# Feed-forward inputs made in the stage before, kept on chip for all batches, and the result stored in eight transfers

**Profile.** One profiled execution on the slowest core, in us unless ns is written; L12 is line 12 of the kernel. 1 busy time (PEld: TensorE's weight loads), 2 busy tenths in 40 slices (PEclk: granted clock), 3 DMA queues, 4 the chain that ended last, 5 costly groups with the idle time before them and its releaser, 6 DMA issues. The chain is left out here.

```text
span 1445.0 us, 21862 instructions
## 1 busy us (share of the span) xinstructions
PE 1263.8 (87%) x5882; PEld 791.8 (55%) x5882; DVE 967.2 (67%) x2784; ACT 709.1 (49%) x1817; POOL 296.8 (21%) x343
## 2 busy tenths in 40 slices
PE   4999999799999999999999599999966668876665
PEld 3666665455555555555555366666545555654554
DVE  5566675567676767777776456666577865668884
ACT  3444444366666666666666244444444423444442
POOL 1000001112121212112111000000156541126663
PEclk8999999899999999999999899999968889997877
DMA  8222221000000000000000022222100000000002
GB/s 226 80 72 86 78 81 44 1 1 1 1 1 2 1 2 1 0 0 1 1 1 1 28 79 71 88 80 76 50 1 0 0 0 1 1 1 1 0 1 58
DMA packets 32403, 44.08 MB, mean 31 GB/s; under 512 B 3944, under 2 KB 14384, under 8 KB 32304
## 3 DMA queue, kind: packets, MB, share of 16 engines
q1 hardware_dynamic: 32304, 42.97, 9.8%
HBM read 40.60 MB, written 2.36 MB: 30 GB/s over the span
## 5 line engine op out<-in xcount | busy, mean ns | idle before, releaser
L1142 ACT ACTIVATE arena<-bank,nmax 128x512 f32<-128x512 f32 (+3 forms) x512 | 264.5, 530 | 195.0 <-DVE nmax L1038 195.0
L1038 DVE CUSTOM_DVE_ANT_0 bank<-bank,mask_kq 128x512 f32<-128x512 f32 (+3 forms) x512 | 238.7, 518 | 145.6 <-PE bank L918 145.3
L686 ACT ACTIVATE hbuf<-tbuf 128x512 f32<-128x512 f32 x256 | 161.2, 632 | 249.8 <-DVE tbuf L584 246.9
L584 DVE SCALAR_TENSOR_TENSOR tbuf<-bank,wb 128x512 f32<-128x512 f32 x256 | 175.2, 690 | 158.4 <-PE bank L790 142.6
L797 PE MATMUL bank<-hbuf,downT 128*128 128x512 f32 x512 | 262.6, 596 | 10.7 <-ACT hbuf L686 10.7
L788 PE MATMUL bank<-yT_hi,upT_hi 128*128 128x512 f32 x256 | 184.2, 720 | 1.7 <-DVE woT_lo L358 1.7
L918 PE MATMUL bank<-q,k 64*128 64x512 f32 (+3 forms) x1024 | 174.6, 459 | 11.2 <-DVE k L1030 7.1
L1201 POOL TENSOR_TENSOR vscaled<-arena,rinv 128x512 f32<-128x512 f32 x64 | 66.9, 1045 | 435.2 <-DVE rinv L1049 435.2
L927 PE MATMUL bank<-arena,vscaled 128*64 128x512 f32 (+3 forms) x1024 | 152.0, 439 | 0.3 <-issue 0.3
L918 PEld LDWEIGHTS bank<-q,k 64*128 64x128 f32 x1024 | 91.1, 187 | 95.4 <-ACT arena L1142 47.0
L427 POOL TENSOR_SCALAR rstd_pow<-mv 128x4 f32<-128x4 f32 x48 | 16.2, 338 | 547.5 <-DVE mv L394 545.6
(11 more groups left out here) (180 smaller groups left out, 2183.2 us busy)
## 6 DMA issues: line engine op xcount, KB each, us to landing
wb<-w_scratch SPq DMA_DIRECT2D x128, 256.0 KB, 3.1
out_dram<-x_res SPq DMA_DIRECT2D x1, 2048.0 KB, 8.7
arena<-in_L_attn_W_qkv_dram SPq DMA_DIRECT2D x3, 512.0 KB, 8.9
arena<-in_L_ffn_w_down_dram SPq DMA_DIRECT2D x1, 1024.0 KB, 7.5
arena<-in_L_attn_W_o_dram SPq DMA_DIRECT2D x1, 512.0 KB, 7.0
x_res<-in_L_attn_x_dram SPq DMA_DIRECT2D x1, 256.0 KB, 2.9
w_scratch<-wT SPq DMA_DIRECT2D x16, 16.0 KB, 1.4
arena<-in_L_ffn_w_down_dram SPq DMA_DIRECT2D x1, 176.0 KB, 3.3
```

Of the source, the lines that this page charges most:

```text
L584: nc.vector.scalar_tensor_tensor(tbuf[g % 3][:, :], bank[g % 3][:, :], 0.0, wb[g // CPE % WBR][:, :], ALU.max, ALU.mult).then_inc(s["t"], 1)
L686: nc.scalar.activation(hbuf[g % 3][:, :], tbuf[g % 3][:, :], ACT.Square).then_inc(s["h"], 1)
L1038: nc.vector.tensor_tensor_reduce(bank[c % 4][:, 0:w], bank[c % 4][:, 0:w], mask_kq[:, 0:w], -1.0, FAR, ALU.add, ALU.min, nmax[g % 2][:, m: ...
L1142: nc.scalar.activation(prob[g % 2][:, h, ROWS[kt]:ROWS[kt + 1]], bank[c % 4][:, 0:S - kt * P], ACT.Exp, scale=-1.0, bias=nmax[g % 2][:, m: ...
```

**Old kernel.**

| | before |
|---|---|
| median of 3 runs, us | 1450.83 |
| profiled execution, us | 1447.57 |
| its span, us | 1445.0 |
| mean granted PE clock | 0.937 |
| PE, PEld busy, us | 1263.8, 791.8 |
| DVE, ACT, POOL busy, us | 967.2, 709.1, 296.8 |
| first and last gate matmul of ffn0 and ffn1 together | 1046.6 and 1418.3 |

**Reference program.**

```python
def fp4_quant_dequant(x):            # blocks of 16 features
    scale = maximum(max(abs(xb)) / 6.0, 1e-12)
    return GRID[searchsorted(MID, abs(xb / scale))] * sign(xb) * scale

def fp4_linear(x, w):
    return einsum('bsk,nk->bsn', fp4_quant_dequant(x), fp4_quant_dequant(w))

def L1_ffn(x):                       # hidden size 352
    h = silu(fp4_linear(x, w_gate)) * fp4_linear(x, w_up)
    return fp4_linear(h, w_down)

x = x + 0.5 * L0_ffn(layernorm(x))   # moe0: 8 experts, top 2, hidden 256
x = x + L0_attn(layernorm(x))        # attn0: 16 heads of 64
x = x + 0.5 * L0_ffn(layernorm(x))   # moe1
x = x + 0.5 * L1_ffn(layernorm(x))   # ffn0
x = x + L1_attn(layernorm(x))        # attn1: one head of 128, causal
x = x + 0.5 * L1_ffn(layernorm(x))   # ffn1, the same weights as ffn0
```

**Patch.** In both ffn stages eight buffers hold the transposed quantised inputs of all batches, where there were two. The stage before an ffn stage (moe1, attn1) makes them as soon as it has finished a batch: a plan of steps per batch is dealt over its own steps, and the stage before is unrolled in full instead of looped. What comes too late for that stage is made in the first units of the ffn stage: batch 7 for ffn0 (batch 6 lacks only its transposes), batch 7 and the quantisation and transposes of batch 6 for ffn1 (batch 5 lacks only its transposes). The ffn stages are unrolled too, and ffn0 no longer waits for moe1 to be done as a whole before its first gate matmul. In attn1 the layernorm of the next batch moves from DVE to POOL as two wide operations and starts one tile earlier, and the copy of K moves from DVE to ACT. ffn0 makes the first layernorm of attn1 on POOL. The result is stored in eight transfers, each when its batch is finished.

```diff
+        f_xT = [carve(S) for _ in range(NB)]
...
-        f_xT = [carve(S), sb("f_xT1", [P, S])[:, :]]
...
+        def ln_norm_pool(pool, s, T, n):
+            pool.wait_ge(s["rstd"], T.of(1, n + 1))
+            pool.wait_ge(s["yT"], T.of(1, n))
+            wide = [P, TPB, D]
+            xs = x[:, T.tile(n):T.tile(n) + TPB, :]
+            nc.gpsimd.tensor_tensor(yn[:, :, :], xs, mv[:, :, 0:1].broadcast_to(wide), ALU.subtract).then_inc(s["nch"], 1)
+            pool.wait_ge(s["nch"], T.of(1, n + 1))
+            by = rstd[:, :].rearrange("p (t a) -> p t a", a=1).broadcast_to(wide)
+            nc.gpsimd.tensor_tensor(yn[:, :, :], yn[:, :, :], by, ALU.mult).then_inc(s["yn"], TPB)
...
+        def a_bn(dve, q, b, updated, count):
+            s, B = q[0], q[1] + b
+            dve.wait_ge(updated, count)
+            for t in range(TPB):
+                nc.vector.bn_stats(f_st6[:, t, :], x[:, b * TPB + t, :]).then_inc(s["dch"], 1)
+        def a_aggr(dve, q, b):
+            s, B = q[0], q[1] + b
+            for t in range(TPB):
+                dve.wait_ge(s["dch"], TPB * B + t + 1)
+                if t == 0:
+                    dve.wait_ge(s["rstd"], B)
+                nc.vector.bn_aggr(f_mv[:, t, :], f_st6[:, t, :]).then_inc(s["stat"], 1)
+        def a_rstd(pool, q, b):
+            s, B = q[0], q[1] + b
+            pool.wait_ge(s["stat"], TPB * (B + 1))
+            pool.wait_ge(s["yn"], TPB * B)
+            nc.gpsimd.tensor_scalar(f_pow[:, :], f_mv[:, :, 1], LN_EPS, None, ALU.add).then_inc(s["pch"], 1)
+            pool.wait_ge(s["pch"], XLINKS * B + 1)
+            nc.gpsimd.tensor_tensor(f_rstd[:, :], f_pow[:, :], minus_half[:, :], ALU.pow).then_inc(s["pch"], 1)
+            pool.wait_ge(s["pch"], XLINKS * B + 2)
+            nc.gpsimd.tensor_tensor(f_shift[:, :], f_mv[:, :, 0], f_rstd[:, :], ALU.mult).then_inc(s["pch"], 1)
+            pool.wait_ge(s["pch"], XLINKS * B + 3)
+            nc.gpsimd.tensor_tensor(f_shift[:, :], f_shift[:, :], minus_one[:, :], ALU.mult).then_inc(s["rstd"], 1)
+        def a_norm(act, q, b, tiles):
+            s, B = q[0], q[1] + b
+            if tiles[0] == 0:
+                act.wait_ge(s["rstd"], B + 1)
+                act.wait_ge(s["xq"], before((XSTEPS - 1) * (B - 1) + X_ACT, True))
+            for t in tiles:
+                nc.scalar.activation(f_yn[:, t, :], x[:, b * TPB + t, :], ACT.Identity, scale=f_rstd[:, t:t + 1],
+                                     bias=f_shift[:, t:t + 1]).then_inc(s["yn"], 1)
+        def a_step(eng, q, b, *ks):
+            s, B = q[0], q[1] + b
+            for k in ks:
+                if k:
+                    eng.wait_ge(s["xq"], (XSTEPS - 1) * B + k)
+                else:
+                    eng.wait_ge(s["yn"], TPB * (B + 1))
+                    eng.wait_ge(s["xf"], B)
+                if k == XSTEPS - 1:
+                    eng.wait_ge(s["yT"], B)
+                x_steps()[k]().then_inc(s["xf" if k == XSTEPS - 1 else "xq"], 1)
+        def a_transpose(pe, q, b, o):
+            s, B = q[0], q[1] + b
+            pe.wait_ge(s["xf"], B + 1)
+            pe.wait_ge(s["xT"], B)
+            for t in range(TPB):
+                last = nc.tensor.transpose(o[:, t * P:(t + 1) * P], f_x[:, t * P:(t + 1) * P], ident[:, :])
+            last.then_inc(s["yT"], 1)
+        def a_copy(act, q, b, o):
+            s, B = q[0], q[1] + b
+            act.wait_ge(s["yT"], B + 1)
+            nc.scalar.activation(f_xT[b], o[:, :], ACT.Copy).then_inc(s["xT"], 1)
...
+        def moe_prepared(name, T, g):
+            if not ahead(name):
+                return []
+            at = [(2 * T.i + n, g - o) for n, o in ((-2, -CH), (-1, 0), (0, CH))]
+            return [(b, k) for b, k in at if b >= 0 and 0 <= k < 2 * CH]
...
+                    for b, k in prepared(T, g):
+                        if k == 5:
+                            a_bn(dve, fed(name), b, s["acc"], Turn(0, 2, base).of(1, b + 1))
+                        if k == 6:
+                            a_aggr(dve, fed(name), b)
+                        if k == 11:
+                            a_step(dve, fed(name), b, 0)
+                        if k == 12:
+                            a_step(dve, fed(name), b, 1, 2, 3)
+                        if k == 14:
+                            a_step(dve, fed(name), b, 6)
+                        if k == 15:
+                            a_step(dve, fed(name), b, 7)
...
-            steps(dve, 2, body, base)
+            steps(dve, 2, body, base, unroll=ahead(name))
...
+                    for b, k in moe_prepared(name, T, g):
+                        if k == 9:
+                            a_norm(act, fed(name), b, (0, 1))
+                        if k == 10:
+                            a_norm(act, fed(name), b, (2, 3))
+                        if k == 13:
+                            a_step(act, fed(name), b, X_ACT)
+                        if k == CH + 5:
+                            a_copy(act, fed(name), b, bank[5])
...
+                        if k == CH + 5:
+                            a_transpose(pe, fed(name), b, bank[5])
...
+        def ffn_late(name):
+            tail = {0: ("bn",), 1: ("norm",), 3: ("steps",), 4: ("v", "mag"), 5: ("t",), 6: ("q",), 7: ("T",)}
+            plan = [(u, k, NB - 1) for u, ks in tail.items() for k in ks]
+            if feeder(name).startswith("moe"):
+                return plan + [(2, "T", NB - 2)]
+            mid = {0: ("steps",), 1: ("v", "mag"), 2: ("t",), 3: ("q",), 5: ("T",)}
+            shifted = {u + (2 if u else 0): ks for u, ks in tail.items()}
+            plan = [(u, k, NB - 1) for u, ks in shifted.items() for k in ks]
+            return [(2, "T", NB - 3)] + [(u, k, NB - 2) for u, ks in mid.items() for k in ks] + plan
...
+            for u in range(NU + 3):
+                late(u)
+                if u < NU:
+                    product(T, u)
+                    h_step(T, u, 1)
+                if 0 <= u - 1 < NU:
+                    h_step(T, u - 1, 7)
+                if u < NU:
+                    h_step(T, u, 2)
+                    h_step(T, u, 3)
+                    h_step(T, u, 4)
+                if 0 <= u - 1 < NU:
+                    h_step(T, u - 1, 8)
+                if 0 <= u - 3 < NU:
+                    add_out(T, u - 3)
+                if u == NU - 5 and following(name):
+                    dve.wait_ge(s["acc"], T.at(JF, UPB))
+                    ln_stats(dve, *following(name)[0:2], 0, TPB)
...
+            if feeder(name).startswith("moe"):
+                host, host_base = M[feeder(name)]
+                pe.wait_ge(host["t"], Turn(NPAIR, 2, host_base).at(G, 0))
+                pe.wait_ge(host["oT"], Turn(NPAIR, 2, host_base).at(2, 0))
+                pe.wait_ge(host["wT"], Turn(NPAIR, 2, host_base).at(2, 0))
+                moved = min(b for _, k, b in ffn_late(name) if k == "T")
+                pe.wait_ge(s["xT"], q[1] + moved)
+            else:
+                pe.wait_ge(after(name), 1)
+            for u in range(NU + 3):
+                if u < NU:
+                    gate_up(T, u)
+                if 0 <= u - 2 < NU:
+                    transpose_h(T, u - 2)
+                if u == 3 and feeder(name).startswith("moe"):
+                    pe.wait_ge(host["acc"], Turn(NPAIR, 2, host_base).of(1, 0))
+                if 0 <= u - 3 < NU:
+                    down(T, u - 3)
+                for at, k, b in ffn_late(name):
+                    if at == u and k == "T":
+                        a_transpose(pe, q, b, bank[7])
...
+        def attn1_prepared(T, j):
+            if not ahead("attn1"):
+                return []
+            at = [(c, J1 * T.i + j - 7 - TPB * c) for c in range(NB)]
+            return [(c, k) for c, k in at if 0 <= k < 12]
...
+                                a_transpose(pe, fed("attn1"), b, bank[7])
...
+                    for b, k in attn1_prepared(T, j):
+                        if k == 1:
+                            a_bn(dve, fed("attn1"), b, s["acc"], TPB * (b + 1))
+                            a_aggr(dve, fed("attn1"), b)
+                        if k == 6:
+                            a_step(dve, fed("attn1"), b, 0, 1, 2, 3)
+                        if k == 8:
+                            a_step(dve, fed("attn1"), b, 6, 7)
                     if j < J1:
-                        if qt == TPB - 1 and not last:
+                        if qt == 2 and J1 * T.i + j < (NB - 2) * TPB:
                             ln_stats(dve, s, T, n + 1, TPB)
-                        if j == TPB and last:
-                            next_stats(dve, "attn1", s, T, s["acc"], TPB)
-                        if j == TPB + 3 and last:
-                            next_norm_vector(dve, "attn1", s, T)
-                    if last and j in (J1 - 1, J1 + 1):
-                        next_quantise(dve, "attn1", {J1 - 1: (0, 1, 2, 3), J1 + 1: (6, 7)}[j])
-                    if j < J1:
-                        if not (last and n == 2):
```

(187 more changed lines are left out.)

184 lines of the change are left out of this document (58 added, 126 removed), and 2 rows, old and new, of the table kinds.

**Predicted.** DVE and PE's in-order queue were taken to bound the two feed-forward stages. Gains of 68 us there, 10 at their starts and 6 at the store, less 12 in moe1 and attn1, gave 72 us, hence 1379 us (range 1352 to 1408).

**Outcome.** New time over old: 0.9468, so faster.

The changed kernel takes 1372.59 us (median of 4 runs, 1371.46 to 1376.2) against 1450.36 us before (median of 4 runs): a ratio of 0.9468 (95% interval 0.945 to 0.9486), 77.8 us less.

A forecast was written before the change was run, and what follows sets the result against it.

The forecast's parts named there:

- That DVE and the in-order queue of PE share the limit in these stages: In both feed-forward stages, DVE and PE's in-order queue together bound a batch of 17.1 us, in halves of 9.9 and 7.2.
- 16 units of 8.6 us falling to 6.0 in each stage: In ffn0 and ffn1, each unit saves 2.6 us without input work: 41 us per stage, 83 us for both.
- 10 us at the starts: At the starts of the feed-forward stages, ready inputs remove some waiting: about 10 us together, an estimate.
- 15 us for the inputs still made in the stages: In ffn0 and ffn1, nearly three of sixteen inputs are still made inside, at about 5 us each, giving back 15 us.
- That the hidden quantisation sets the unit once the input is gone: In the feed-forward stages, the chain of the hidden quantisation remains as the limit of a unit, estimated at 6.0 us.
- The store, about 6 us: At the kernel's end, only one batch's store stays behind the last addition, saving about 6 us of 8.7.
- 1 us per set of transposes in moe1, 7 us: In moe1, bound by PE, seven added sets of transposes cost about 1 us each; DVE can take the rest.
- 5 us lost in attn1: In attn1, some 5 us of added DVE work per batch fills DVE, less work moved off it; 5 us lost.
- The slower course that was named: In attn1 and moe1, in-order queues wait 10 us per batch, ffn units stay near 8: about 1462 us; chance of slower 0.02.

**Why the prediction was right, and which of its terms were off.**

The kernel became 77.8 us faster, and **the main cause is that the input work of the feed-forward stages no longer stands inside their units.** The proof is the kernel before with that work left out inside ffn0 and ffn1 and nothing moved (the transposes and copies of the inputs stayed): it took 1381.56 us against 1448.84, 67.3 us less, and its two stages lasted 227.5 us together, as the changed kernel's do (227.6, before 292.6). Other candidates are small: unrolling the loops alone gave 1.6 us, and the eight stores shortened the tail by 6.4.

- **That DVE and the in-order queue of PE share the limit in these stages: right for PE's queue, argued for DVE.** When PE transposed a constant instead of waiting for the quantised input, and the input work of the other engines stayed, the kernel gained 17.7 us of the 67.3. The rest came only when the work itself went. That took work off DVE, POOL and ACT together, so DVE's part alone is not shown; its busy share (228.9 of 273.5 us in the two stages with PE's wait gone) speaks for it.
- **The granted clock, which the prediction left out.** It rose from 0.76 and 0.80 to 0.89 and 0.90 in the two stages. The same 640 gate, up and down matmuls were busy for 173.5 us before and 151.3 after; these 22.2 us are an estimate of the most that the clock gave by itself out of the 65.0, if all of them had been waited for. No run separated it.
- **16 units of 8.6 us falling to 6.0 in each stage, less 15 us for inputs still made there, so 68 us, and 10 us at the starts: right in kind, too large by 13 us.** The two stages lost 65.0 us. A unit is counted from one SiLU to the next. The 8.6 was read from the middle of ffn1, where every unit carries input work. The first input of a stage was ready before it began, and the last batch makes none, so the average was 8.1 us over the 15 steps from first to last SiLU (8.4 and 8.3 over the seven whole batches alone). The 6.0 was close, but by luck in part: the row cited for it is the start of one POOL multiplication and gives no length. The units of the changed kernel average 6.2 with the late inputs in them. From the first SiLU to the last ffn0 saves 28.0 us (121.5 less 93.5) and ffn1 27.2 (120.3 less 93.0). From the first gate matmul to the first SiLU ffn0 saves 3.5 us and ffn1 0.6, where 10 were foreseen; behind the last SiLU ffn0 saves 5.1 and ffn1 0.5.
- **15 us for the inputs still made in the stages: twice too much.** With all input work left out of the changed kernel ffn0 got no shorter (112.1 us against 112.0) and ffn1 7.1 us shorter (108.5 against 115.6), so they cost about 7. Before that deduction 93 us were foreseen for the two stages, and 72.0 came off (292.6 less 220.6).
- **That the hidden quantisation sets the unit once the input is gone: by the trace it is half of the loop.** In ffn1 the products of two units of a batch started 8.73 us apart, and the next one 4.38 us later. In the longer half POOL's last multiplication releases PE's transposes, PE's queue then runs the down matmuls and the next gate and up, and DVE waited 2.96 us for the up matmul. That half ran at a granted clock of 0.72 (1338.4 to 1344.5 us). One batch later, at 1.00 (1351.5 to 1356.1 us), it lasted 7.06 us: the down matmuls took 1.50 us instead of 2.21, the gate matmuls 1.35 instead of 2.35.
- **The store, about 6 us: right.** The tail behind the last addition went from 9.2 to 2.8 us, and is 9.2 again with the one store put back.
- **1 us per set of transposes in moe1, 7 us: too high.** moe1 grew by 1.7 us; leaving all input work out of the changed kernel gave back 3.0. PE was busy 219.58 us of 224.30, 2.7 more than before; DVE took another 19 us of work there and PE stood idle no longer for it (4.7 us, before 5.7).
- **5 us lost in attn1: the step that failed.** attn1 did not get longer (96.0 us, before 96.6), and not because the input work is free there. Without any input work the changed kernel's attn1 lasts 82.8 us, so that work costs 13.2 us in it, the largest part of what all input work still costs (1372.59 less 1353.47, 19.1 us). What hid it is that attn1, apart from it, became 13.8 us shorter than before (82.8 against 96.6). Normalisation on POOL and the copy of K on ACT are part of that: put back on DVE, they made attn1 100.3 us, 4.3 longer. The rest of the 13.8 (statistics a tile earlier, the first input of ffn1 no longer made at attn1's very end, a clock of 1.00 instead of 0.98) was not run by itself.
- **Where the 13.2 us sit, as the traces show it.** PE is busy 4.8 us longer with the input work (81.21 against 76.39, with 20 more transposes and a clock of 0.96 instead of 1.00), and idle 8.4 us longer. It waited 8.5 us for DVE's additions to x, against 0.8 without the input work, and 3.6 us for the layernorm that POOL now makes, against none; for ACT's copies it waited less (0.9 against 3.6). The additions stand behind input steps in DVE's queue, though DVE is busy only 65.7 of 96.0 us. The layernorm stands behind the input's last multiplication, for which POOL's queue waited 19.5 us for DVE. Before, PE waited 9.3 us for the additions and 6.0 for the layernorm, then made by DVE. No run took one of these waits away alone.

The total of 1379 us was 6 us high, inside the range, and it came that close by two errors that cancel: a gain of the ffn stages too large by 13 us and a cost in moe1 and attn1 too large by 11 (12 foreseen, 1.1 measured). Between the profiled spans 70.8 us were gained where 72 were summed; the medians lie 77.8 apart since the profiled run of the changed kernel was its slowest and that of the kernel before (1447.57 us) was faster than its four timed ones (1449.76 to 1451.01). The slower course that was named, in-order queues making DVE's and PE's work in attn1 and moe1 wait by 10 us per batch while the units stay near 8, for 1462 us, did not come: the units fell to 6.2, and the input work cost 3.0 us in moe1 and 13.2 in attn1 for all batches together. Its 1462 does not follow from the numbers beside it.

One part of the gain was in no term of the sum. In ffn1 before, the 704 wide DVE step L283, which reads two operands from SBUF, took 0.88 us with POOL idle (at 1367.10 us) and 1.73 beside POOL's multiplication (at 1357.59 us). Its average over the two ffn stages went from 1.18 to 1.00 us when most of the input's multiplications had left the stages. A rule of the Trainium skill, on the page "SBUF — State Buffer", section "Who interferes with whom", is that a DVE instruction with two SBUF inputs contends with a GpSimd instruction that reads SBUF. The trace agrees.

**What to carry to other kernels.**

Before moving work to another stage, price it there by what stands behind it in each in-order queue, not by the busy share of the engine: the input work cost 3 us in moe1 and 13 us in attn1, where PE waited 8.5 us for additions that stood behind input steps in DVE's queue and 3.6 us for a layernorm in POOL's. When a stage that took on work keeps its length, leave that work out once; equal lengths can hide a gain and a loss of the same size. Average a unit over its whole stage, first and last turns included, before multiplying by the number of units.

**What was not expected of the hardware.**

A small DVE instruction was held until a POOL instruction ended. The timeline of the changed kernel, where POOL's L290 runs from 1290.44 to 1291.82:

```profile
1290.20 0.32 DVE L283 TENSOR_SCALAR xscale<-xmax 128x32 f32<-128x32 f32 x1
1290.44 1.38 POOL L290 TENSOR_TENSOR arena<-arena,bscale 128x704 f32<-128x704 f32 x1
...
1290.55 1.31 DVE L284 TENSOR_SCALAR xnudged<-xmax 128x32 f32<-128x32 f32 x1
...
1291.88 0.87 PE L1517 MATMUL bank<-ident,arena 128*128 128x128 f32 x6 [0.99 <-POOL arena L290]
1291.89 0.35 DVE L285 RECIPROCAL xinv<-xnudged 128x32 f32<-128x32 f32 x1
```

The same step on 32 columns runs 16 times in this kernel: 0.18 us in the median, and here 1.31, ending as POOL ends. Also, POOL's power on 4 columns per partition took 1.04 us (at 1372.91 us in the kernel before), as long as a subtraction or a product over 512 columns (1.04, L413 and L416 in attn1 of the changed kernel).
